# Identity products on TensorE ahead of its waits, a new order of the instructions, roots on GpSimd and a regrouped product

## The edit

`fill` issues a number of identity products between its wait for the buffer and its return. The number comes from a table with one digit (base 36) for each of 1563 fills: 456 fills have a digit above zero, the largest is 25, and all digits together are 1506. A product has a 128x128 identity of 16 bits as weights and 512 columns, and it writes the buffer that the step's own products then overwrite. In the steps that called `fill` after the wait for their data, the two now stand the other way round. `RUNS` has new numbers. The eight-column root of the front's norms goes to GpSimd as one power, and VectorE waits for it; the 160-column roots stay on VectorE. The products of the last step of the linear attention come in three groups, one for each kind of operand, in place of three kinds in turn for each tile of tokens. No step of the reference's arithmetic is left out.

```diff
+WARM_TABLE = """
+001000606000000010100000000000010020000012400000151101100000001000040050101004002000000000001010130000000200000200071i41540100030000008001500010012000
...
+"""
 RUNS = """
-234 1 4 1 2 1 9 1 1 2 3 1 3 2 1 3 2 1 1 3 8 1 2 3 1 1 1 1 2 1 7 1 2 4 1 5 1 3 3 1 1 9 1 1 1 1 2 2 1 3 2 2 2 2 1 1 2 1 1 1 1 4 1 5 2 2 1 2 2 1 1 2 2 1
...
+240 1 1 1 8 1 3 1 1 2 3 1 2 2 1 1 1 1 2 1 1 2 1 2 10 4 2 1 1 2 1 1 4 2 1 4 1 3 3 1 1 8 3 2 2 1 3 2 3 4 1 10 2 2 3 1 2 1 1 1 3 1 3 2 1 4 3 1 1 2 2 2 1
...
+def keep_warm():
+
+    counts = "".join(WARM_TABLE.split())
+    keys = [key for key in plan().at if key not in COLD]
+    assert len(counts) in (0, len(keys)), (len(counts), len(keys))
+    out = dict.fromkeys(plan().at, 0)
+    out.update(zip(keys, (int(c, 36) for c in counts)))
+    return out
...
@@ fill @@
             if n:
                 pe.wait_ge(sg(f"free_{kind}{k}"), n)
-            return banks[kind][k][:, :]
+            bank = banks[kind][k][:, :]
+            for _ in range(WARM[key]):
+
+                pe.matmul(bank[:, 0:512].rearrange("p (a b) -> p a b", b=128), ident16[:, :],
+                          ident16[:, :].unsqueeze(1).to_broadcast([128, 4, 128]), start=True, stop=True, skip_group_check=True)
+            return bank
...
@@ to_t, and alike in the other steps @@
+                    p = fill(pe, b, "toT", i)
                     pe.wait_ge(sg("src"), 5 * b + i + 1)
-                    p = fill(pe, b, "toT", i)
...
@@ the last product of the linear attention @@
+                    p = fill(pe, b, "lo")
                     pe.wait_ge(sg("l_A"), b + 1)
-                    p = fill(pe, b, "lo")
+                    for t in range(NT):
+                        pe.matmul(p[:, 128 * t:128 * t + HL], lA[:, t, :], lkt[:, t, :],
+                                  start=(t % 4 == 0), stop=False, skip_group_check=True)
+                    for t in range(1, NT):
+                        c = 128 * t
+                        pe.matmul(p[:, c:c + HL], lqT[:, c:c + 128], lM[:, t, :], start=False, stop=True, skip_group_check=True)
                     for t in range(NT):
                         c = 128 * t
-                        pe.matmul(p[:, c:c + HL], lA[:, t, :], lkt[:, t, :], start=True, stop=(t == 0))
-                        if t:
-                            pe.matmul(p[:, c:c + HL], lqT[:, c:c + 128], lM[:, t, :], start=False, stop=True)
-                        ins = pe.matmul(p[:, c + HL:c + HL + 1], lqz[:, c:c + 128], ones[0:HL, :], start=True, stop=True)
+                        ins = pe.matmul(p[:, c + HL:c + HL + 1], lqz[:, c:c + 128], ones[0:HL, :],
+                                        start=False, stop=True, skip_group_check=True)
...
@@ layer_norm, VectorE; alike in setup @@
+                    signals(dve.tensor_scalar(st_m[:, 0:NT], st_a[:, 0:NT], 1.0 / D, 1e-5, ALU.mult, ALU.add), "spread")
                     yield front_at(b, name, 1)
-                    link(dve.tensor_scalar(st_m[:, 0:NT], st_a[:, 0:NT], 1.0 / D, 1e-5, ALU.mult, ALU.add))
-                    rsqrt(NT)
+                    dve.wait_ge(sg("root"), counts["spread"])
                     signals(dve.tensor_tensor(X[:, :, :], X[:, :, :], per_token(D), ALU.mult), "src")
...
@@ GpSimd @@
+                def token_root(n):
+
+                    pool.wait_ge(sg("spread"), n)
+                    pool.tensor_tensor(st_y[:, 0:NT], st_m[:, 0:NT], minus_half[:, 0:NT], ALU.pow).then_inc(sg("root"), 1)
...
```

More of the change, by code:

```diff
@@ L112, in front_labels @@
     for a in range(2):
-        add(("nrm", a), 0, 8, 0, 7)
+        add(("nrm", a), 0, 4, 0, 3.5)
+        add(("root", a), 0, 3, 0, 1.2)
         add(("toT", a), 2, 3.5, 1.1)
@@ L263 @@
 FRONT, BACK = front_labels(), back_labels()
+COLD = (("w_down",), ("w_kv",), ("w_b1",), (0, "toT", 0))
+WARM_TABLE = """
+001000606000000010100000000000010020000012400000151101100000001000040050101004002000000000001010130000000200000200071i41540100030000008001500010012000
+010000202070063006102203020000141031304220000000200000400000000135000000000330000100000025002020000000000003200000000010000000000000000031000220284080
+00100000pe3004207a47252235401700410005001000000000000000000000200100402257k4i2c00913300000g44000000000000090060002100000000200000000000270000201030000
+001030500302000122000000000000000000000400010502000012001310000000004500000621260031000223000000000000000000012000010121200031070010004130000000002026
+000000000000000000400003000000000000000000000000010002003000000000000152530000005400523101007209305120100100000001132000001700377140041102000010000000
+00020000000121250000008300000000528112d000000034212010500000000310052000000031000100000000000000000000100000010320000000000000000000000502140200000310
+500b54000000000000000150a07000000000000000013000000000620150000055620000000003800001200000000000000000011000010010000000020000000202000250002200004000
+000000000000010330000040000005728a3a40000000000000015212620730124e07400022000000000220022132339241010523200030a35b000000000003000503200400100000000200
+000000022011000222200000000000000000000000000004210210004000000000000000000000000040000013402200000000000009300332270322110000300000000000000000135111
+0200100e28a4131230011000100302000300000001000000000000201161000030000101100002220050000300000000000000008250014000002070450000000000400000000000000030
+000000000000300000000600000000000724100202000000000001061000003
+"""
 F_AT = {label: i for i, (label, _) in enumerate(FRONT)}
@@ L327, in plan @@
     return t
+def keep_warm():
[5 more added lines that the diff above has]
+    return out
 ORDER = order()
+WARM = keep_warm()
 ZEROS = 7
@@ L763, in project_heads @@
                     yield front_at(b, "At", a, half)
+                    p = fill(pe, b, "At", a, half)
                     pe.wait_ge(sg("A"), 4 * b + 2 * a + half + 1)
-                    p = fill(pe, b, "At", a, half)
                     for t in range(4):
@@ L769, in project_heads @@
                     yield front_at(b, "wo", a, half)
+                    p = fill(pe, b, "wo", a, half)
                     is_free(pe, b, "At", a, half)
-                    p = fill(pe, b, "wo", a, half)
                     for t in range(4):
@@ L784, in global_units @@
                         p = fill(pe, b, "S", half, g, kc, jp).rearrange("p (j n) -> p j n", j=2)
+                        if half == 0 and n_ == 0:
+                            for i in range(2):
+                                is_free(pe, b, "qT", 0, i)
+                            is_free(pe, b, "kT", 0)
                         q0 = 512 * half + 512 - n
@@ L812, in local_half @@
                         p = fill(pe, b, "S1", half, g)
+                        if half == 0 and g == 0:
+                            for i in range(2):
+                                is_free(pe, b, "qT", 1, i)
+                            is_free(pe, b, "kT", 1)
+                            is_free(pe, b, "vwin")
                         for k in range(2):
@@ L837, in local_half @@
                     yield front_at(b, "Ot1", half)
+                    p = fill(pe, b, "Ot1", half).rearrange("p (T j n) -> p T j n", T=2, j=4)
                     pe.wait_ge(sg("OT"), 10 * b + 8 + half + 1)
-                    p = fill(pe, b, "Ot1", half).rearrange("p (T j n) -> p T j n", T=2, j=4)
                     for T in range(2):
@@ L859, in front @@
                                 yield front_at(b, "qkv", a, i)
-                                is_free(pe, b, "toT", a)
                                 if b == 0:
@@ L863, in front @@
                                 p = fill(pe, b, "qkv", a, i).rearrange("p (t n) -> p t n", t=4)
+                                is_free(pe, b, "toT", a)
                                 for t in range(4):
@@ L878, in front @@
                                 yield front_at(b, "qT", a, i)
+                                p = fill(pe, b, "qT", a, i).bitcast(F16).rearrange("p (j n) -> p j n", j=2)
                                 pe.wait_ge(sg("split"), 2 * b + a + 1)
-                                p = fill(pe, b, "qT", a, i).bitcast(F16).rearrange("p (j n) -> p j n", j=2)
                                 for j in range(2):
@@ L892, in front @@
                                 for half in range(2):
[L893 to L899, removed]
+                                    if half:
+                                        yield from merged(global_units(b, 1), out_heads(b, 0))
+                                    else:
+                                        yield from global_units(b, 0)
                                 yield from out_heads(b, 1)
                             else:
[L902 to L905, removed]
                                 yield from merged(local_half(b, 0), local_half(b, 1))
@@ L911, in front @@
                         to_t(b, 2, XX[b % 2], as_is)
-                        is_free(pe, b, "toT", 2)
                         yield front_at(b, "gate", 0)
                         p = fill(pe, b, "gate")
```

(73 more changed lines are left out.)

## What the kernel has to compute

```python
x = L0_attn_hidden                                   # (4, 1024, 128)
x = _layernorm(x + _L0_attn_ref(x, ...))             # 16 heads of 8, 4 key heads; causal, then window 32
x = _layernorm(x + _L0_ffn_ref(x, ...))              # top 2 of 8 experts, 128 -> 512 -> 128
x = _layernorm(x + _L1_attn_ref(x, ...))             # linear attention, 64 wide, scanned over T
x = _layernorm(x + _L1_ffn_ref(x, ...))              # 2 layers: windowed attention (8 heads of 64), gated feed-forward

def _layernorm(x, axis=-1, eps=1e-05):
    m = jnp.mean(x, axis=axis, keepdims=True)
    v = jnp.var(x, axis=axis, keepdims=True)
    return (x - m) / jnp.sqrt(v + eps)
```

## The kernel as it stood

| | us |
|---|---|
| time before, median of 3 (2574.96 to 2602.82) | 2594.02 |
| profiled execution, its own time | 2597.1 |
| span of the profiled execution | 2595.0 |
| TensorE busy with matmuls (PE) | 1797.0 (69%) |
| TensorE loading weights (PEld, overlaps PE) | 1159.3 (45%) |
| VectorE busy (DVE) | 1288.8 (50%) |
| ScalarE busy (ACT) | 1164.6 (45%) |
| GpSimd busy (POOL) | 711.5 (27%) |
| granted TensorE clock, mean over the span | 0.805 of full |

### Its profile

One profiled execution on the slowest core, in us unless ns is written; L12 is line 12 of the kernel. 1 busy time (PEld: TensorE's weight loads), 2 busy tenths in 40 slices (PEclk: granted clock), 3 DMA queues, 4 the chain that ended last, 5 costly groups with the idle time before them and its releaser, 6 DMA issues. The chain is left out here.

```text
span 2595.0 us, 37740 instructions
## 1 busy us (share of the span) xinstructions
PE 1797.0 (69%) x13975; PEld 1159.3 (45%) x13975; DVE 1288.8 (50%) x2580; ACT 1164.6 (45%) x2710; POOL 711.5 (27%) x634
## 2 busy tenths in 40 slices
PE   1874374479867885488866795748986687667776
PEld 1123272335345573334334584523444566435454
DVE  4124204756365535665374433465647632567574
ACT  1652040267642561167833273136764265135453
POOL 0420202064310521064230412025531143033230
PEclk8786596599987897689977597668998688789897
DMA  4000250000000440000000251000000043000000
GB/s 121 1 1 1 89 164 14 4 13 18 5 17 5 140 138 11 4 17 18 1 21 1 90 155 44 4 9 13 17 5 9 26 154 109 4 17 22 13 17 13
DMA packets 52936, 99.06 MB, mean 38 GB/s; under 512 B 11424, under 2 KB 26004, under 8 KB 52628
## 3 DMA queue, kind: packets, MB, share of 16 engines
q1 hardware_dynamic: 48659, 88.26, 11.7%
q0 software_dynamic: 4096, 8.40, 1.1%
HBM read 66.02 MB, written 13.83 MB: 31 GB/s over the span
## 5 line engine op out<-in xcount | busy, mean ns | idle before, releaser
L2077 POOL TENSOR_TENSOR back_arena<-back_arena 128x512 f32<-128x512 f32 x128 | 162.7, 1274 | 740.2 <-DVE back_arena L1905 740.0
L1258 ACT ACTIVATE front_arena<-PD 128x1024 f32<-128x1024 f32 (+3 forms) x384 | 294.4, 816 | 129.3 <-PE PD L790 127.9
L1127 PE MATMUL PB<-wqkv,hT 128*128 128x512 f32 x384 | 239.9, 718 | 47.5 <-issue 16.8
L2024 POOL TENSOR_TENSOR front_arena<-front_arena,tri 128x256 f32<-128x256 f32 x256 | 195.9, 780 | 274.9 <-ACT front_arena L1258 274.3
L1399 ACT ACTIVATE back_arena<-PB,fnm 128x128 f32<-128x128 f32 x512 | 181.2, 369 | 101.7 <-DVE fnm L1912 101.3
L746 PE MATMUL PH<-front_arena 128*32 128x512 f32 (+3 forms) x1536 | 190.6, 573 | 42.2 <-POOL front_arena L2024 26.8
L2082 POOL TENSOR_TENSOR fy<-fm,minus_half 128x16 f32<-128x16 f32 x64 | 187.3, 2927 | 114.4 <-DVE fm L1928 112.4
L1912 DVE TENSOR_REDUCE fnm<-PB 128x4 f32<-128x512 f32 x128 | 88.3, 690 | 226.0 <-PE PB L1147 225.4
L1934 DVE TENSOR_TENSOR back_arena<-back_arena,frd 128x512 f32<-128x512 f32 x128 | 163.5, 1277 | 4.4
L1147 PE MATMUL PB<-back_arena 64*64 64x128 f32 x2048 | 149.7, 289 | 0.0
L2067 POOL TENSOR_TENSOR bs_y<-bs_m,minus_half 128x4 f32<-128x4 f32 x24 | 24.3, 1013 | 449.1 <-DVE bs_m L1848 449.1
(11 more groups left out here) (273 smaller groups left out, 3826.2 us busy)
## 6 DMA issues: line engine op xcount, KB each, us to landing
front_arena<-in_W SPq DMA_DIRECT2D x60, 514.0 KB
W<-in_W SPq DMA_DIRECT2D x32, 514.0 KB
back_arena<-back_arena SPq DMA_DIRECT2D x128, 128.0 KB, 2.4
y_rows<-front_arena SPq DMA_DIRECT2D x20, 256.0 KB, 5.5
front_arena<-x_rows SPq DMA_DIRECT2D x8, 512.0 KB, 4.4
X<-in_L_attn_hidden SPq DMA_DIRECT2D x64, 32.0 KB, 1.8
out_y<-Nb SPq DMA_DIRECT2D x64, 32.0 KB, 1.6
front_arena<-x_rows SPq DMA_DIRECT2D x4, 448.0 KB, 5.3
```

Source lines behind the costliest of these rows:

```text
L1127: pe.matmul(p, hT[:, 128 * i:128 * i + 128], wqkv[:, l, c:c + 512], start=True, stop=True).then_inc(filled(b, "f" + n, l, i), 1)
L1258: act.activation(pb[:, :, 0:n], p[:, :, 0:n], ACT.Exp, scale=INV_SQRT_HD).then_inc(freed(b, "S", half, g, kc, jp), 1)
L2024: pool.tensor_tensor(pb, pb, tri[:, :].unsqueeze(1).to_broadcast([128, 2, 128]), ALU.mult).then_inc(sg("masked"), 1)
L2077: pool.tensor_tensor(T1[k % 2][:, hs, :], T1[k % 2][:, hs, :], T2[:, hs, :], ALU.add).then_inc(sg("rot"), 1)
```

## A guess before measuring

TensorE was taken as busiest (1797.0 of 2595.0 us) but not saturated, waiting for the front's vector chain at a low clock. 120 - 46 + 15, about 89 us off, gave 2505 us, 2400 to 2600 in 8 of 10 cases.

## On the chip

Run time went down by 1.7%.

The changed kernel takes 2545.13 us (median of 10 runs, 2538.92 to 2563.34), the kernel before 2593.72 us in the same comparison (10 runs). The ratio is 0.9832, with a 95% interval of 0.9799 to 0.9865: 1.7% faster, some 44 us. That lies inside the forecast range, but only half of the forecast 89 us came.

A forecast was written before the change was run, and what follows sets the result against it.

The forecast's parts named there:

- the higher clock: Identity products in TensorE's idle holes raise the granted clock from 0.805; at most some 350 us of matmul time, 120 us on the path.
- products outlast their holes: Where a group of identity products outlasts its hole it delays real work: 456 places at an estimated 0.1 us, 46 us lost.
- the grouped product: Last linear product: grouping takes switches between unlike shapes out of 16 records at 430 ns a batch; 15 us in four batches.
- the Pool roots: Front's norms: one instruction on Pool with two signals replaces eleven small VectorE instructions; zero on the path.
- the way to end slower: Holes shift, groups outlast them by 0.4 us: 182 us eat the 135 gained, about 2640 us; slower by over 1%: 0.19.
- The duration that the forecast took for a product: 384 ns per identity product, from a 16-bit 128x512 row: up to 578 us, under TensorE's 798 us without a matmul.

## Afterwards

### Why the prediction was wrong

Forecast were 2505 us and a gain of 89 us (3.4%), from three terms: 120 us from the higher clock, 46 us lost where products outlast their holes, and 15 us from the grouped product; the Pool roots were put at nothing, and the order had no term. Measured was a ratio of 0.9832, a gain of some 44 us. The direction was right, and the range held the time; the size was half, and the sum was made up of other things than forecast: that the range held the time is luck, as its largest terms, the clock's gain and the products' cost, together gave nothing.

**The main cause: the identity products, all together, changed nothing.** With the products alone taken out of the changed kernel it ran at 0.9819 of the kernel before, with them at 0.9832, although the granted clock is 0.803 without them and 0.890 with them. The products were expected to give 120 - 46 = 74 us; they gave none, because the delays that they put in front of ready work on TensorE took back what the clock gave.

**The step that failed** is the cost of the products: "456 places at an estimated 0.1 us cost 46 us". It rested on the picture that a product stands ahead of a wait for data, so that it fills a hole and sticks out a little at its end. In the trace of the changed kernel 373 of the 456 places, with 1191 of the 1506 products, have no hole: the data were there before the first product began, and the step waited for its bank or for TensorE itself. There the whole group is delay. At 188 of these places the source alone shows it: no wait stands between the products and the step's first matmul. At one place, ahead of transposes of the residual `Xb`, the data were 39 us old, the granted clock was 1.00 already, and 25 products held up the step by 5.4 us. All delays, from the data's arrival or the first product, whichever is later, to the step's own first matmul, add up to 297 us, 0.65 us a place. How much of them reaches the end of the kernel was not measured by itself. But the kernel without the 1191 products is faster than the one with all, 0.9618 beside 0.9832 (some 56 us, give or take 18), though its granted clock is 0.835 and not 0.890. So these products alone took some 56 us more than they gave there, and their cost is that plus what their clock gave; forecast were 46 us for all places. The forecast had named delays of 0.4 us a place as the way to end slower, with a chance of 0.19, but for another reason, holes that shift; most places never had one.

That the products' time ahead of ready work cancels the clock's gain is shown by three runs. With each product cut from 512 to 256 columns at the same places, the clock fell to 0.862 and the kernel became faster, 0.9685. With only the 315 products of the 83 places that do have a hole, it ran at 0.9618, 2.0% under none at all. With only the 1191 products of the 373 places without one, at 0.9837, no better than none, although its clock was 0.872. Whether as few products at places without a hole would cost as little as the 315 was not run.

**The gain from the clock** was forecast as 120 us on the path. The kernel's own matmuls took 1794.1 us without products and 1652.6 us with them, 140 us less (250 us less without the time that they share with identity products); how much of it lies on the path is not measured by itself, since no run has the clock without the products' time. The 315 products with a hole took 2.0% off, some 52 us, at a clock of 0.835, so at least that much of such a gain reaches the end. Whether 120 us was the right size stays open; if it was, the cost was about 120 us too, by estimate 0.26 us a place in place of 0.1.

The duration that the forecast took for a product, 384 ns, was an upper bound, as it said. The 25 products of that place need 5.56 us from the first start to the last end, and one lasts 379 ns at the upper level, so they start (5.56 - 0.38) / 24 = 0.216 us apart. The Trainium skill, "TensorE: Matmul & The Clock Gate", section "Back-to-back issue gap", gives N / 2.4 + 2.5 ns as the isolated gap from one matmul to the next at the full clock, which is 216 ns for 512 columns; the trace agrees for these 25. By the spacing measured 1506 products take 1506 x 0.216 = 325 us at the upper level, near the 297 us of delays: most of their time stood in front of ready work.

**The grouped product** was forecast at 15 us. In the kernel with only the small parts of the change its step took 29.6 us in four sequences, from the first start to the last end, in place of 41.8: 12.3 us less, near the forecast. But the granted clock of these stretches rose too, to 1.00 from 0.68 in one of them, and in the sequence where it hardly moved (0.50 beside 0.52) the step took 10.1 in place of 11.9 us, so how much the grouping gives by itself is not shown. That kernel ran at 0.9906, some 24 us less, with the Pool roots and the swapped waits in it too.

**The Pool roots** were put at zero. VectorE waits 31.7 us for 19 of the 20 of them, 1.7 us each, in place of working through eleven instructions that started 0.2 us apart, 2.2 us. By VectorE's time that is some 10 us; its effect on the kernel's time was not measured alone.

**The new order** was left out of the sum. Without products it is worth 0.9% (0.9819 beside 0.9906), as much as the small parts; why is not isolated. With the products it is worth 3.2% (0.9832 beside 1.0152): in the old order the same products cost 2.5%. Counted with the products taken out first, the whole gain that was measured is the order and the small parts, about half each.

### What to carry to other kernels

Filler on an engine that works in order is free only where the engine would wait anyway, so look in the trace, place by place, for when the data of the step behind it arrive, and put none where they are there first. Where the source has no wait behind the filler, the whole filler delays that step. The wait for a bank ends before such filler starts, so it is no hole for it. A higher granted clock and a shorter matmul time are no proof of a gain; take the filler out again and compare. Where it breaks even, split it by place or halve its length before keeping or dropping it: here a fifth of the products, at the places with late data, gave 2.0%, and all of them gave nothing.

### What the runs showed of the hardware

A product's record shows less of the clock than the spacing of its neighbours does. At the lower level, 1.2 GHz (granted clock 0.50 in this stretch), the same 512-column products start twice as far apart; this is the timeline of the kernel after at one such group:

```profile
778.39 1.89 PE L537 MATMUL PD<-ident 128*128 128x512 f16 x4
...
778.79 0.15 PEld L537 LDWEIGHTS PD<-ident 128*128 128x128 f16 x1 [0.28 <-issue]
...
779.21 0.15 PEld L537 LDWEIGHTS PD<-ident 128*128 128x128 f16 x1 [0.28 <-issue]
```

Their weight loads stand 0.42 us apart, beside 0.216 us at the upper level. A single record grows less: its longest is 634 ns beside the median of 379. By these two spacings a filler product delays a ready step about twice as long where the clock is low.

GpSimd's power takes longer with each column, by the profile's spans, which are rough on this engine: 1029 ns for 128x4, 1660 for 128x8 and 2945 for 128x16, about 160 ns a column above some 390 ns:

```profile
L2135 POOL TENSOR_TENSOR fy<-fm,minus_half 128x16 f32<-128x16 f32 x64 | 188.5, 2945 | 129.0 <-DVE fm L1967 127.3
...
L2045 POOL TENSOR_TENSOR st_y<-st_m,minus_half 128x8 f32<-128x8 f32 x20 | 33.2, 1660 | 400.9 <-DVE st_m L1587 356.8 <-DVE st_m L1610 44.1
L2120 POOL TENSOR_TENSOR bs_y<-bs_m,minus_half 128x4 f32<-128x4 f32 x24 | 24.7, 1029 | 265.0 <-DVE bs_m L1887 265.0
```
